# Four-layer attention and feed-forward kernel: most of each top-1 routing moves into the last attention steps

**Trace summary.** How to read it: one execution, slowest core, us unless ns; L and a number is a source line. 1 busy time by engine, 2 the same in 40 slices (tenths; PEclk the granted TensorE clock), 3 DMA queues, 4 the chain that set the end, 5 groups by cost and what they waited for, 6 DMA issues and landing times. The chain is left out here.

```text
span 1296.3 us, 31212 instructions
## 1 busy us (share of the span) xinstructions
PE 1014.2 (78%) x9662; PEld 753.3 (58%) x9662; DVE 788.2 (61%) x2776; ACT 648.1 (50%) x1908; POOL 579.8 (45%) x823
## 2 busy tenths in 40 slices
PE   2638999598899688871948999719678888888858
PEld 2524555387787566651936666519546566556547
DVE  5846777455655478851437777514577667666744
ACT  2733665333332377740415566404256777777743
POOL 3735777600000376705558566054464445444510
PEclk9876999799999699975977999859889999999979
DMA  3090000210000000001271000002200000000001
GB/s 104 20 368 11 2 0 5 105 52 1 1 0 1 7 12 8 5 2 43 61 249 62 10 8 3 2 33 61 58 22 13 9 5 7 8 8 7 2 1 34
DMA packets 37070, 45.55 MB, mean 35 GB/s; under 512 B 4976, under 2 KB 31344, under 8 KB 35952
## 3 DMA queue, kind: packets, MB, share of 16 engines
q1 hardware_dynamic: 28608, 23.89, 5.6%
q10 hardware_dynamic: 6320, 16.30, 3.5%
q0 software_dynamic: 2048, 4.20, 1.0%
HBM read 29.36 MB, written 15.01 MB: 34 GB/s over the span
## 5 line engine op out<-in xcount | busy, mean ns | idle before, releaser
L382 ACT ACTIVATE shared<-bank 128x512 f32<-128x512 f32 x192 | 104.2, 594 | 51.6 <-PE bank L260 49.2
L627 POOL CAST ks<-pcol 128x16 bf16 (+1 forms) x32 | 8.6, 270 | 245.8 <-DVE qkv L506 186.5
L1626 ACT ACTIVATE shared<-bank,m 128x128 f32<-128x128 f32 x256 | 89.9, 376 | 44.4 <-DVE m L1696 44.3
L1805 POOL TENSOR_TENSOR shared<-shared,rec 128x512 f32<-128x512 f32 x64 | 79.3, 1246 | 65.6 <-DVE rec L1701 65.6
L527 DVE TENSOR_REDUCE m<-bank 128x4 f32<-128x512 f32 x128 | 82.3, 684 | 42.8 <-PE bank L230 42.6
L1799 POOL TENSOR_TENSOR early<-early 128x1024 f32<-128x1024 f32 x32 | 60.9, 1904 | 88.7 <-ACT early L1603 88.7
L619 POOL TENSOR_TENSOR ks<-qkv,one 128x384 bf16<-128x384 f32 x96 | 69.7, 726 | 49.9 <-PE bank L204 33.0
L997 ACT ACTIVATE grouped<-bank 128x512 f32<-128x512 f32 x64 | 37.8, 597 | 90.7 <-PE bank L927 90.6
L521 DVE CUSTOM_DVE_ANT_0 shared<-bank,amf 128x128 bf16<-128x128 f32 x256 | 56.7, 286 | 33.4 <-issue 33.4
L1358 DVE TENSOR_SCALAR shared<-bank,b1s 128x128 f32<-128x128 f32 x92 | 28.0, 347 | 80.0 <-PE bank L1173 77.8
L619 POOL TENSOR_TENSOR qs<-qkv,one 128x384 bf16<-128x384 f32 x96 | 69.1, 719 | 3.8
(11 more groups left out here) (335 smaller groups left out, 2997.9 us busy)
## 6 DMA issues: line engine op xcount, KB each, us to landing
rows_in<-w SPq DMA_DIRECT2D x4, 2048.0 KB, 14.7
ctx<-in_ctxT SPq DMA_DIRECT2D x64, 64.0 KB, 1.8
early<-in_w ACTq DMA_DIRECT2D x2, 2048.0 KB
w<-in_w ACTq DMA_DIRECT2D x2, 2048.0 KB
early<-in_w ACTq DMA_DIRECT2D x3, 1024.0 KB, 17.3
early<-rows_in SPq DMA_DIRECT2D x46, 64.0 KB, 1.8
rows_in<-shared SPq DMA_DIRECT2D x46, 64.0 KB, 1.6
w3qkv<-in_w3qkv ACTq DMA_DIRECT2D x1, 1536.0 KB
```

Of the source, the lines that this page charges most:

```text
L382: nc.scalar.activation(K.pt[:, u % 2, :], K.pC[u % 2][:, :], ACT.Exp).then_inc(K.exp_done, 1)
L1626: op = nc.scalar.activation(K.pt[:, u % 2, a * T:(a + 1) * T], K.pS[u % 2][:, a * T:(a + 1) * T], ACT.Exp, bias=K.m[:, h:h + 1], accum_out ...
L1805: nc.gpsimd.tensor_tensor(p, p, K.rec[:, 4 * u:4 * u + 4].unsqueeze(2).to_broadcast([T, 4, T]), ALU.mult).then_inc(K.p3_ready.sem, 1)
```

**Timings so far.**

- median of three runs: 1300.63 us (1295.92 to 1301.18)
- profiled execution, its own time: 1298.1 us
- its span in the trace: 1296.3 us
- busy TensorE / weight load / VectorE: 1014.2 / 753.3 / 788.2 us
- busy ScalarE / GpSimd: 648.1 / 579.8 us

**Reference program.**

```python
# layers 1 and 2, for x of 2048 rows
xn = (x - mean(x)) / sqrt(var(x) + 1e-5)
logits = xn @ w_gate + b_gate                 # 8 experts
e = argmax(logits); p = softmax(logits)[e]
x = x + p * (relu(xn @ W1[e] + b1[e]) @ W2[e] + b2[e])
# layer 3: attention with 16 heads of 64, then a dense gated block
q, k = head_norm(xn @ Wq), head_norm(ctx @ Wk)
x = x + softmax(q k^T / 8) (ctx @ Wv) @ Wu + bu
x = x + (silu(xn @ Wg) * (xn @ Wup)) @ Wdown
```

**Patch.** In layers 1 and 2 the statistics, normalisation, transposes and logits of batches 0 to 11 are issued in the last steps of the attention pipeline, their choice, ranks, slots and scatters at its end; the last four batches follow as a second part, with its own ranks, whose onehot matrix holds zeros where a part isn't there yet. The transposed rows (rxT) move to another buffer, and the last residual of layer 2 moves from GpSimd to VectorE. In layer 3's attention ScalarE's and VectorE's orders are changed, and the first group of the dense block is transposed, copied and split inside the last step; the second group's transposes come after its first product, and the normalisations of groups 2 and 3 after its first two gated products. Cut to its core:

```diff
         if a.exists():
             row_scores(a, 1)
+        if lay and s.static() and s.c == B - 1:
+            wait(pe, K.smax_done, 4 * (k0 + B))
+            route_transpose(nc, pe, K, lay, 1)
         if s.exists():
             probs_v(s, 0)
             probs_v(s, 1)
+        if lay and s.static() and s.c == B - 1:
+            route_logits(nc, pe, K, lay, 0)
+            route_transpose(nc, pe, K, lay, 2)
+        if lay and s.static() and s.c == B:
+            route_ranks(nc, pe, K, lay, 0)
         if pr.exists():
             transpose_o(pr)
...
         if s.exists():
             probs_v(s, 2)
             probs_v(s, 3)
+        if lay and s.static() and s.c == B - 2:
+            wait(pe, K.qt_done, k0 + B)
+            route_transpose(nc, pe, K, lay, 0)
+        if lay and s.static() and s.c == B - 1:
+            route_logits(nc, pe, K, lay, 1)
+            route_logits(nc, pe, K, lay, 2)
...
             keep_mT(s)
         if pr.exists():
             keep_heads(pr)
+        if lay and s.static() and s.c == B - 1:
+            route_keep(nc, act, K, lay, 0)
+        if lay and s.static() and s.c == B:
+            route_counts(nc, act, K, lay, 0)
...
         if s.exists():
             exp(s, 0)
             exp(s, 1)
+        if lay and s.static() and s.c == B - 1:
+            route_keep(nc, act, K, lay, 1)
...
         if lay and nx.exists():
             keep_kT(nx)
+        if lay and s.static() and s.c == B - 4:
+            route_rstd(nc, act, K, lay, 0)
+            route_rstd(nc, act, K, lay, 1)
+        if lay and s.static() and s.c == B - 3:
+            route_rstd(nc, act, K, lay, 2)
+        if lay and s.static() and s.c == B - 1:
+            route_keep(nc, act, K, lay, 2)
...
-        if lay == 1:
+        if lay == 1 or (lay == 2 and s.static() and s.c == B - 1):
             dve.wait_ge(K.y_done, k + 1)
             nc.vector.tensor_tensor(batch(K.x, s.n), batch(K.x, s.n), K.yb[:, :], ALU.add).then_inc(K.x_done, 1)
...
+        if lay and s.static() and s.c == B:
+            route_slots(nc, dve, K, lay, 0)
...
+        if lay and s.static() and s.c == B - 4:
+            route_stats(nc, dve, K, lay, 0)
+            route_stats(nc, dve, K, lay, 1)
+        if lay and s.static() and s.c == B - 3:
+            route_normalise(nc, dve, K, lay, 0)
+            route_normalise(nc, dve, K, lay, 1)
+            route_stats(nc, dve, K, lay, 2)
+        if lay and s.static() and s.c == B - 2:
+            route_normalise(nc, dve, K, lay, 2)
+        if lay and s.static() and s.c == B - 1:
+            route_choose(nc, dve, K, lay, 0)
...
-        if lay != 1 and pr.exists():
+        if (lay == 0 or (lay == 2 and not (s.static() and s.c == B))) and pr.exists():
             residual(pr)
+        if lay and s.static() and s.c == B:
+            route_scatter(nc, pool, K, lay, 0)
...
+def route_transpose(nc, pe, K, kind, g):
+
+    F = K.ffn[kind]
+    wait(pe, F.xn_ready, g + 1)
+    wait(pe, F.xT_done, g - 1)
+    for b in range(GB):
+        mm = nc.tensor.transpose(route_bank(K, g)[:, b * T:(b + 1) * T], K.rx[:, g * GB + b, :], K.ident[:, :])
+    mm.then_inc(F.xT_ready.sem, 1)
...
+def route_bank(K, g):
+
+    return (K.pP, K.pN)[g % 2]
...
+def route_logits(nc, pe, K, kind, g):
+    F = K.ffn[kind]
+    wait(pe, F.xT_done, g + 1)
+    for b in range(GB):
+        n = g * GB + b
+        mm = nc.tensor.matmul(K.pL[:, n * E:(n + 1) * E], K.rxT[:, g % 2, b * T:(b + 1) * T], F.gate, start=True, stop=True)
+    mm.then_inc(F.l_ready.sem, 1)
...
+def route_ranks(nc, pe, K, kind, part):
+
+    use = 2 * (kind - 1) + part + 1
+    pos = K.pN[:, 0:T + E]
+    onehot = K.oneh[:, :, :].rearrange("p b e -> p (b e)")
+    wait(pe, K.r_onehot, use)
+    nc.tensor.matmul(K.pL[:, 256:256 + T], onehot, K.onesb[:, :], start=True, stop=True).then_inc(K.r_cnt, 1)
+    wait(pe, K.r_cnt_done, use)
+    wait(pe, K.ffn[kind].xT_done, 2 + 2 * part)
+    nc.tensor.matmul(pos, K.cnt[:, :], K.blocks[:, :], start=True, stop=False, skip_group_check=True)
+    nc.tensor.matmul(pos[:, 0:T], K.onesb[:, :], K.base[:, :], start=False, stop=False, skip_group_check=True)
+    nc.tensor.matmul(pos[:, 0:T], K.before[:, :], onehot, start=False, stop=True,
+                     skip_group_check=True).then_inc(K.r_pos, 1)
+
...
+    wait(pe, K.r_slot, 2 * r + 1)
+    route_transpose(nc, pe, K, kind, 3)
+    route_logits(nc, pe, K, kind, 3)
+    route_ranks(nc, pe, K, kind, 1)
     for sem, count in F.raw:
         pe.wait_ge(sem, count)
...
+def route_rstd(nc, act, K, kind, g):
+    F = K.ffn[kind]
...
+    wait(act, F.var_ready, g + 1)
+    cut = slice(g * GB, (g + 1) * GB)
+    c = Chain(act, F.rstd_step, g, 1)
+    c.link(nc.scalar.activation(K.rln[:, cut], K.rmv[:, cut, 1], ACT.Ln, bias=K.eps[:, :]))
+    nc.scalar.activation(K.rrs[:, cut], K.rln[:, cut], ACT.Exp, scale=-0.5).then_inc(F.rstd_ready.sem, 1)
...
+def route_keep(nc, act, K, kind, g):
+    F = K.ffn[kind]
+    wait(act, F.xT_ready, g + 1)
+    wait(act, F.l_ready, g - 1)
+    nc.scalar.copy(K.rxT[:, g % 2, :], route_bank(K, g)[:, :]).then_inc(F.xT_done.sem, 1)
...
+def route_counts(nc, act, K, kind, part):
+    wait(act, K.r_cnt, 2 * (kind - 1) + part + 1)
+    nc.scalar.copy(K.cnt[:, :], K.pL[:, 256:256 + T]).then_inc(K.r_cnt_done, 1)
...
-        rstd(g)
-        if g:
-            keep_group(g - 1)
-    keep_group(B // GB - 1)
-    wait(act, F.d_ready, 1)
+    route_rstd(nc, act, K, kind, 3)
+    route_keep(nc, act, K, kind, 3)
+    route_counts(nc, act, K, kind, 1)
+    wait(act, F.d_ready, 2)
     nc.scalar.activation(K.re[:, :, :], K.rd[:, :, :], ACT.Exp).then_inc(F.e_ready.sem, 1)
-    wait(act, K.r_cnt, r + 1)
-    nc.scalar.copy(K.cnt[:, :], K.pL[:, 256:256 + T]).then_inc(K.r_cnt_done, 1)
     act.wait_ge(K.r_table, r + 1)
...
+def route_choose(nc, dve, K, kind, part):
+
+    F, p = K.ffn[kind], PARTS[part]
...
+    rl, rh1, rd, oneh = (t[:, p, :] for t in (K.rl, K.rh1, K.rd, K.oneh))
+    wait(dve, F.l_ready, (3, 4)[part])
+    c = Chain(dve, F.gate_step, 0, 5)
+    c.base += 7 * part
+    logits = K.pL[:, 0:T].rearrange("p (b e) -> p b e", b=B)[:, p, :]
+    c.link(nc.vector.tensor_tensor(rl, logits, row(K.row({1: "bg1", 2: "br2"}[kind])), ALU.add))
+    c.link(nc.vector.reduce_max(K.rm[:, p], rl, AX.X))
+    c.link(nc.vector.tensor_tensor(rh1, rl, wide(K.rm), ALU.is_equal))
+    c.link(nc.vector.tensor_tensor(rh1, rh1, row(K.desc), ALU.mult))
+    c.link(nc.vector.reduce_max(K.ri[:, p], rh1, AX.X))
+    c.done()
+    nc.vector.tensor_tensor(oneh, rh1, wide(K.ri), ALU.is_equal).then_inc(K.r_onehot, 1)
+    nc.vector.tensor_tensor(rd, rl, wide(K.rm), ALU.subtract).then_inc(F.d_ready.sem, 1)
...
+def route_slots(nc, dve, K, kind, part):
+
+    F, p, use = K.ffn[kind], PARTS[part], 2 * (kind - 1) + part + 1
+    dve.wait_ge(K.r_pos, use)
+    dve.wait_ge(K.r_onehot, use)
+    wait(dve, F.d_ready, part + 1)
+    c = Chain(dve, F.gate_step, 0, 2)
+    c.base += 5 + 7 * part
+    c.link(nc.vector.tensor_tensor(K.rl[:, p, :], K.pN[:, 0:T].rearrange("p (b e) -> p b e", b=B)[:, p, :], K.oneh[:, p, :], ALU.mult))
+    c.link(nc.vector.reduce_sum(K.rslot[:, p], K.rl[:, p, :], AX.X))
+    c.done()
+    nc.vector.tensor_copy(K.slot[:, p], K.rslot[:, p]).then_inc(K.r_slot, 1)
+
...
-        stats(g)
-        normalise(g - 1)
-    normalise(B // GB - 1)
-    choose()
+    route_stats(nc, dve, K, kind, 3)
+    route_normalise(nc, dve, K, kind, 3)
+    route_choose(nc, dve, K, kind, 1)
+    route_slots(nc, dve, K, kind, 1)
     tiles()
     top_prob()
...
+def route_scatter(nc, pool, K, kind, part):
+    wait(pool, K.r_slot, 2 * (kind - 1) + part + 1)
+    wait(pool, K.ffn[kind].xn_ready, 3 + part)
+    pool.wait_ge(K.zeroed, 16 * 5)
+    for b in range(PARTS[part].start, PARTS[part].stop):
+        nc.gpsimd.indirect_dma_start(K.rows_in, bass.IndirectOffsetOnAxis(ap=K.slot[:, b:b + 1].bitcast(U32), axis=0),
+                                     K.rx[:, b, :], None).then_inc(K.r_scattered, 16)
...
 def routed_pool(nc, pool, K, kind):
     F, r = K.ffn[kind], kind - 1
-    wait(pool, K.r_slot, r + 1)
-    pool.wait_ge(K.zeroed, 16 * 5)
-    for b in range(B):
-        nc.gpsimd.indirect_dma_start(K.rows_in, bass.IndirectOffsetOnAxis(ap=K.slot[:, b:b + 1].bitcast(U32), axis=0),
-                                     K.rx[:, b, :], None).then_inc(K.r_scattered, 16)
+    route_scatter(nc, pool, K, kind, 1)
     for sem, count in F.raw:
...
             transpose_p(s, 0)
             transpose_p(s, 1)
             row_scores(s, 1)
+        if s.static() and s.c == B:
+            out_transpose(nc, pe, K, 0)
         if pr.exists():
...
         if s.exists():
             exp(s, 2)
-            exp(s, 3)
+        if s.static() and s.c == B:
+            out_keep_xT(nc, act, K, 0)
         if pr.exists():
             keep_y(pr)
+        if s.exists():
+            exp(s, 3)
         if n3.exists():
```

(136 more changed lines are left out.)

**Outcome.** The kernel now needs 3.1% less time.

The changed kernel takes 1258.05 us, the median of four runs (1256.41 to 1262.61), against 1298.81 us before (1295.92 to 1301.18): a ratio of 0.9693, 95% interval 0.9658 to 0.9728. The profiled execution is the longest of the four, 1262.61 us.

The account below looks back on a forecast made before the run. It took top-1 stages without overlap, layer 3's chain through three engines in each step, and the last stage's idle TensorE as the limits: 1300.6 - 24 - 16 - 2 = 1259 us, range 1238 to 1283.

Parts of the forecast that it names:

- The stages: Top-1 stages of layers 1 and 2: twelve scatters run during the last group's routing, about 12 us saved each, 24 us together.
- The cost: TensorE's last attention steps before each top-1 stage: inserted logits and transposes delay them by an estimated 5 us.
- Layer 3's attention: Sixteen steps, each one chain through ScalarE, TensorE and VectorE: new orders shorten each by 1 us net, 16 us.
- The dense block: Last stage: first product comes earlier after 5.40 us of idle TensorE, but ScalarE's table and last batch hold it: 2 us.

**Why the prediction was right.**

The kernel went from 1298.81 to 1258.05 us, where 1259 us was forecast from 1300.6. The main cause is that GpSimd's scatters start earlier in the two top-1 stages: with all else of the change kept and the scatters alone issued late, the kernel took 1279.4 us, which is 0.9834 of the kernel before where the whole change is 0.9693: 18 of 41 us gone by the start of the scatters alone (in the traces of the two stages, 23.5 of 25.4 us).

- **The stages, forecast 24 us.** The argument was that sixteen scatters of some 1.2 us each are issued one after the other on GpSimd and nothing overlaps them, so that twelve started early, while the last four batches are still normalised and routed, move the whole row of scatters forward. The traces give 10.3 us for layer 1 and 15.1 us for layer 2, 25.4 us; neither is the 12 us that was forecast for each. In layer 2 the sixteen scatters still take 20 us (830.51 to 850.68 us, 1.27 us apart; the 19.2 us of the forecast run from the first issue to the last), and the routing of the last four batches is done at 841.45 us, inside them: GpSimd sets the end of the stage. With the scatters held back until then, the stages gained 1.9 us in all, so the early routing by itself was nearly worthless: what it took off the stage, it added to attention.
- **The cost, forecast 5 us per stage.** Attention ends 5.1 us later in layer 2, and 9.9 us later in layer 1. In layer 1 the last four output projections were 6.6, 6.7, 4.9 and 4.4 us apart and are 8.9, 9.4, 7.1 and 7.1 us apart now: each of the four steps pays. In layer 2 (8.2, 8.2, 6.7 and 4.4 us before; 8.2, 8.8, 8.5 and 7.1 us now) the first two took the work in almost free. Two differences show. In these two steps VectorE had been idle for about 3 us each in layer 2, where the change adds 2.3 and 3.2 us of work to it, but for 2.2 us each in layer 1, where it adds 2.8 and 3.4 us. And in layer 1 the granted clock of TensorE fell from 1.00 to 0.81 and 0.84 in them, so that the same number of matmuls was busy for 1.5 and 1.2 us longer, while in layer 2 it stayed at 1.00. What such a fall costs shows in four other kernels with the same top-1 code: with the clock at 0.83 in layer 2's second step, that step took 10.3 us instead of 8.8 us, and the stage gained 13.5 us instead of 15.1 us. The forecast had no term for the clock. That VectorE's idle time is the other reason is read from the traces and wasn't tried.
- **Layer 3's attention, forecast 16 us: the term that was mis-sized, 10.4 us measured.** The argument was a chain through three engines that loses 1 us in each of sixteen steps. The step did lose 0.88 us (18.52 to 17.64 us), but only nine steps lost about that, 7.9 us in all: the first two are 0.6 and 0.3 us longer than before, and of the last four, with less in the pipeline, one lost 0.5 us, two nothing, and the very last 3.0 us with its projection, which ran in 1.95 instead of 3.68 us. The long first two are not the new order's own: with layer 3's changes alone they took 17.9 and 17.6 us, and this attention was 13.5 us shorter than before, closer to the forecast. In the first of them VectorE's eight additions of the experts' rows took 3.8 us in the changed kernel and 2.2 us before; why is open.

  The reason given for the step was half right. With the v copy put back behind the reciprocal a step is 0.30 us longer: it had held up the q projection. ScalarE's two moves give 0.59 us together, but either one put back alone costs 0.09 us or nothing. Two paths meet before the k evictions: ScalarE's own order, and GpSimd's scaling of the last probabilities with their transposes and those of k behind it. With the new order the k evictions wait for those transposes (0.71 us idle); with y's eviction put back alone 0.21 us of that idle time are left, with the copy put back alone none, and only both together make ScalarE the later path by more than 0.09 us.
- **The dense block, forecast 2 us, measured 4.9 us.** ScalarE's table load and the last batch were thought to hold it. They hold ScalarE's first activation, but the products of the first two hidden blocks and the second group's transposes no longer wait for either: the first product starts 0.55 us after the last output projection ends, where it was 7.0 us.
- **The sum.** 25.4 + 10.4 + 4.9 = 40.7 us, and 40.8 us between the medians. That these agree so closely is partly luck: the two profiled executions differ by 35.5 us, as stretches that the change leaves alone took 5.1 us longer in the changed one. The forecast's 42 us is close, by luck too, because 6 us too many in layer 3 met 4 us too few in the other two. Half of the change by itself agrees: with layer 3's changes alone the kernel took 1284.7 us against 1303.3 us, 18.7 us less, and its trace has 13.5 us of that in layer 3's attention and 4.9 us behind it.

**What to carry to other kernels.**

Where a queue of small issues ends a stage, its start time is what counts: start it with whatever part is ready, and let the rest of the preparation run beside it; earlier preparation without an earlier start gained almost nothing here. Work put into a pipeline's last steps costs what those steps have no idle time for, so count it per step, from the step lengths of that very layer, and look at the granted clock in them: where the new work makes TensorE wait, its own matmuls can become slower as well. And before a saving is multiplied by a number of steps, look at how many of them run in the steady length.

**What the runs showed of the hardware.**

The logits cost less inside attention than in a stage of their own. Views by window (stretch, length, then busy us and instructions of PE, PEld, DVE, ACT and POOL, granted clock of PE, DMA), before:

```profile
843.50:847.50 4.00, 3.86 (x20) 3.76 (x18) 0.11 (x1) 0.59 (x1) 0.00 (x0) 0.50 0.00 0
```

Changed, inside attention and then in the stage:

```profile
824.50:826.50 2.00, 2.00 (x22) 1.97 (x19) 0.00 (x0) 0.69 (x2) 0.00 (x0) 1.00 0.00 0
836.00:838.50 2.50, 1.88 (x8) 1.78 (x8) 0.19 (x2) 0.30 (x1) 1.89 (x3) 0.50 0.13 43
```

Before, sixteen passes took 3.42 us at a granted clock of 0.50, the lower of its two levels (1.2 GHz), in a stage that TensorE entered after 4.4 us of idle time; the two groups that run in the middle of attention took 1.95 us for sixteen at 1.00 (2.4 GHz). The last group, after 3.8 us of idle TensorE, is back at 0.50 and takes 1.88 us for eight.

The same wait doesn't always end in the same clock. In layer 2's step from batch 12 to 13 TensorE waits 1.43 us for a copy of ScalarE in the changed kernel and 1.44 us in the kernel with ScalarE's copy of layer 3 put back, in the same order of instructions; behind it the granted clock stays at 1.00 in the first (811.80 to 814.40 us) and is 0.55 on average in the second (809.09 to 812.87 us). Why isn't shown.

A scatter's own row isn't its end. GpSimd is busy for 0.97 us per scatter and issues the next 1.27 us after the one before, while the last scatter's rows land 2.25 us after its issue. The Trainium skill, "Perfetto Trace Analysis", section "DMA Instruction — SWDGE (GPSIMD)", says that the profiled end of such an instruction is the end of descriptor generation and not of the data movement; the trace agrees that the row's end, after 0.97 us, is not the landing, after 2.25 us; what GpSimd does in its 0.97 us no run shows.
